# Opening of a fused decoder stack: one transfer for the rows, context first on the second queue, and the query bias by products of one column

**Trace summary.** The page is one execution under the profiler, slowest core; times in us unless marked ns, Lnnn a source line. Parts: engine busy times, 40 slices in busy tenths (PEclk is TensorE's granted clock), DMA queues, the critical chain, the costliest instruction groups (busy, mean ns, idle before and its releaser), DMA issues.

```text
span 198.2 us, 3572 instructions; the slowest of 8 cores (195.7 to 198.2 us)
## 1 busy us (share of the span) xinstructions
PE 175.9 (89%) x1266; PEld 141.0 (71%) x1266; DVE 114.5 (58%) x298; ACT 98.7 (50%) x287; POOL 32.9 (17%) x45
## 2 busy tenths in 40 slices
PE   8799989989699999999977999889969888799882
PEld 2688666657599879998955979777548445578841
DVE  4062798854500367749994667669995199822031
ACT  2153499852575055562170572536980269617510
POOL 8504200008000001356682000000000200000000
PEclk9999999999999999999999999999999999999999
DMA  4714578999991084000000000000000000000000
GB/s 96 219 41 119 119 189 205 317 328 336 335 345 77 0 251 175 3 0 2 0 0 3 2 0 0 3 0 0 0 0 3 0 5 0 2 3 0 0 0 26
DMA packets 5666, 15.88 MB, mean 80 GB/s; under 512 B 866, under 2 KB 3570, under 8 KB 4882
## 3 DMA queue, kind: packets, MB, share of 16 engines
q1 hardware_dynamic: 5360, 15.34, 25.4%
q10 hardware_dynamic: 290, 0.33, 0.6%
HBM read 14.94 MB, written 0.72 MB: 79 GB/s over the span
## 4 chain that ended last, share of the span: by engine, by line
PE 64%; DVE 16%; ACT 9%; issue 5%; DMA 3%; POOL 1%; SPq 1%; DVEq 0%; POOLq 0%; ACTq 0%
PE bank L724 28%; PE bank L909 6%; ACT AREA L1181 5%; PE bank L889 5%; PE bank L731 4%; DMA W<-wts 3%; PE bank L692 2%; PE bank L961 2%; PE bank L1007 2%; DVE AREA L1454 2%; PE bank L863 2%; DVE SP L1556 2%; PE bank L763 2%; PE bank L880 2%; DVE AREA L1457 1%
## 5 line engine op out<-in xcount | busy, mean ns | idle before, releaser
L724 PE MATMUL bank<-AREA,W 128*128 128x128 f32 x288 | 35.0, 278 | 1.3 <-ACT AREA L1192 0.7
L724 PEld LDWEIGHTS bank<-AREA,W 128*128 128x128 f32 x288 | 33.2, 192 | 2.8 <-DVE AREA L1481 1.1
L889 PE MATMUL bank<-CON,AREA 128*128 128x128 f32 x128 | 19.6, 278 | 4.2 <-ACT AREA L1181 4.1
L889 PEld LDWEIGHTS bank<-CON,AREA 128*128 128x128 f32 x128 | 14.0, 140 | 9.8 <-issue 9.3
L724 PE MATMUL bank<-Y,W 128*128 128x128 f32 (+1 forms) x120 | 17.0, 293 | 2.3 <-DVE Y L1421 2.0
L1181 ACT ACTIVATE AREA<-AREA,NM 128x256 f32<-128x256 f32 x32 | 15.9, 501 | 6.2 <-DVE NM L1457 6.0
L724 PEld LDWEIGHTS bank<-Y,W 128*128 128x128 f32 x120 | 14.9, 191 | 5.7 <-DVE Y L1421 2.8
L1146 ACT ACTIVATE Y<-AREA 128x256 f32<-128x256 f32 x12 | 5.0, 416 | 27.7 <-DVE AREA L1403 27.7
L1181 ACT ACTIVATE AREA<-bank,NM 128x256 f32<-128x256 f32 x32 | 14.8, 478 | 3.7 <-DVE NM L1445 3.7
L692 PE MATMUL bank<-IDLE 128*128 128x512 bf16 x52 | 15.1, 423 | 1.0 <-DVE IDLE L1293 1.0
L909 PE MATMUL bank<-AREA,VP 128*32 128x128 f32 (+1 forms) x192 | 14.8, 312 | 0.0
(11 more groups left out here) (189 smaller groups left out, 307.7 us busy)
## 6 DMA issues: line engine op xcount, KB each, us to landing
W<-wts SPq DMA_DIRECT2D x2, 2048.0 KB, 12.3
W<-wts SPq DMA_DIRECT2D x2, 768.0 KB, 14.7
W<-wts SPq DMA_DIRECT2D x1, 1536.0 KB, 28.6
W<-wts SPq DMA_DIRECT2D x1, 1280.0 KB, 20.4
W<-wts SPq DMA_DIRECT2D x1, 1152.0 KB, 17.4
W<-wts SPq DMA_DIRECT2D x1, 1024.0 KB, 24.1
W<-wts SPq DMA_DIRECT2D x2, 256.0 KB, 5.6
SP<-con SPq DMA_DIRECT2D x1, 512.0 KB, 15.3
```

What stands on the lines that cost most here:

```text
L724: last = pe.matmul(ps[:, mt * n:(mt + 1) * n], wt(name, kt, m0 + mt * P, m0 + (mt + 1) * P), rhs(kt), start=(kt == 0 and not opened), stop ...
L889: last = pe.transpose(ps[:, kt * S + i * R:kt * S + (i + 1) * R], PR[:, (BEFORE[k] + v) % HEADS, i, kt * P:(kt + 1) * P], ident)
```

**Starting point.**

- time, median of 2 runs: 200.11 us (199.75 to 200.48)
- the profiled execution's own time: 200.01 us
- its span, slowest core (core 7): 198.2 us
- spans of cores 0 to 7: 198.0, 197.4, 197.0, 195.7, 196.7, 196.4, 197.4, 198.2 us
- PE busy: 175.9 us (89%)
- DVE, ACT, POOL busy: 114.5 (58%), 98.7 (50%), 32.9 us (17%)
- share of the chain that ended last: PE 64%, DVE 16%, ACT 9%, issue 5%, DMA 3%
- 16 DMA engines, queue q1 / q10: 25.4% / 0.6% of their time

**Reference program.**

```python
x = layer_norm(hidden_states, ln1_w, ln1_b)            # D = 256
q = (x @ q_w + q_b).reshape(B, LQ, H, HD)              # H = 16 heads, HD = 16
k = (encoder_hidden_states @ k_w + k_b).reshape(B, LK, H, HD)
v = (encoder_hidden_states @ v_w + v_b).reshape(B, LK, H, HD)
scores = jnp.einsum('bhqd,bhkd->bhqk', q, k) * (1.0 / np.sqrt(HD))
...
attn = jax.nn.softmax(scores, axis=-1)
```

**Patch.**

- The two transfers of the rows (one for each stream) become one with one semaphore. On the second queue (ScalarE's) the context goes ahead of the constants.
- Opening order: 11 idle matmuls in place of 9, then both averages, then the first key tile, then both variances.
- The query bias: after the variances, and ahead of the second key tile, four products of weights with one column of the norm's bias (`fold_bias`, used later in the kernel already) go to a bank of their own. VectorE adds them to the query bias and scales a copy (`bias_put`). The matmuls of 256 columns that did this in the query banks are gone; ScalarE and VectorE add the bias when they empty the banks.
- The factor -HD^-0.5 of the first query tile moves into the selection columns: GpSimd scales where it copied. The second query tile is scaled when its bank is emptied, as before.

```diff
-    out = [("table", LOG_EXP), ("warm", 9), ("center", 0, 0), ("k", 0, 0), ("center", 1, 0), ("key_mask",), ("k_split", 0, 0)] + each(("rstd", 0))
-    out += [("k", 0, 1), ("q_bias", 0), ("k_split", 0, 1), ("bias_put", 0)] + split("q", 0) + [("masks",), ("q_stack", 0, 0), ("v", 0)]
+    out = [("table", LOG_EXP), ("warm", 11)] + each(("center", 0)) + [("k", 0, 0), ("key_mask",), ("k_split", 0, 0)] + each(("rstd", 0))
+    out += [("fold_bias", 0), ("bias_put", 0), ("k", 0, 1), ("k_split", 0, 1)] + split("q", 0) + [("masks",), ("q_stack", 0, 0), ("v", 0)]
...
-FOLDED = {0: (), 4: ("qkv1", 2 * DT), 5: ("q2", DT)}
+FOLDED = {0: ("q0", DT), 4: ("qkv1", 2 * DT), 5: ("q2", DT)}
...
-            for s in range(STREAMS):
-                sp.dma_start(stream(X, s), xT[:, :, s]).then_inc(rows_loaded[s], 16)
+            sp.dma_start(X[:, :, :, :], xT).then_inc(rows_loaded, 16)
...
-            def bias_of_queries(tile):
...
-                pe.matmul(ps[:, 0:S], ident, vcol("q0_b", tile).to_broadcast([P, S]), start=True, stop=False)
-                for kt in range(DT):
-                    pe.matmul(ps[:, 0:S], wt("q0", kt, tile * P, (tile + 1) * P), vcol("ln0_b", kt).to_broadcast([P, S]), start=False, stop=False)
...
+            act.dma_start(C[:, :, :], cT).then_inc(context_loaded, 16)
             act.dma_start(CON[:, 0:CEARLY], con[:, 0:CEARLY]).then_inc(const_loaded, 16)
-            act.dma_start(C[:, :, :], cT).then_inc(context_loaded, 16)
...
             def queries(k, tile):
+                act.wait_ge(query_bias_ready, k + 1)
                 if k:
-                    act.wait_ge(query_bias_ready, k)
...
-                biased(("q", k, tile), QUERIES, k, tile, columns(k), 0.0, -float(HD) ** -0.5)
+                if tile == 0:
+
+                    biased(("q", k, tile), QUERIES, k, tile, columns(k), vcol("q0_b"), 1.0)
+                    return
+                biased(("q", k, tile), QUERIES, k, tile, columns(k), QB[:, k, tile:tile + 1], -float(HD) ** -0.5)
...
-                    dve.scalar_tensor_tensor(rest, ps[:, 0:S], -float(HD) ** -0.5, parts[0], ALU.mult, ALU.subtract).then_inc(drain_sem(key), 1)
+                    dve.scalar_tensor_tensor(rest, ps[:, 0:S], vcol("q0_b"), parts[0], ALU.add, ALU.subtract).then_inc(drain_sem(key), 1)
...
-                last = pool.tensor_copy(SELECT[:, c, :, g * HD:(g + 1) * HD], ident.rearrange("p (r h) -> p h r", h=HPT))
+                last = pool.tensor_scalar(SELECT[:, c, :, g * HD:(g + 1) * HD], ident.rearrange("p (r h) -> p h r", h=HPT), -float(HD) ** -0.5, None, ALU.mult)
```

More of the change, by code:

```diff
@@ L464, in per_stream @@
             return [sem(f"{name}_{s}") for s in range(STREAMS)]
-        rows_loaded = per_stream("rows_loaded")
+        rows_loaded = sem("rows_loaded")
         norm_squared, norm_rstd, norm_scaled = per_stream("norm_squared"), per_stream("norm_rstd"), per_stream("norm_scaled")
@@ L716, in weights_there, with linear @@
                 pe.wait_ge(chunk_loaded[WPLACE[name][0]], 16)
-            def linear(key, name, rhs, n=R, kts=DT, m0=0, mts=DT, opened=False):
+            def linear(key, name, rhs, n=R, kts=DT, m0=0, mts=DT):
                 weights_there(name)
-                ps = bank(key) if opened else open_bank(key)
+                ps = open_bank(key)
                 for mt in range(mts):
@@ L724, in linear @@
                         last = pe.matmul(ps[:, mt * n:(mt + 1) * n], wt(name, kt, m0 + mt * P, m0 + (mt + 1) * P), rhs(kt),
-                                         start=(kt == 0 and not opened), stop=(kt == kts - 1))
+                                         start=(kt == 0), stop=(kt == kts - 1))
                 close_bank(key, last)
@@ L768, in values @@
                 values_of(("v", k), key_rows(k), *kv_weight[k][1])
-            def bias_of_queries(tile):
[L772 to L775, removed]
-                pe.matmul(ps[:, 0:S], ident, vcol("q0_b", tile).to_broadcast([P, S]), start=True, stop=False)
-                for kt in range(DT):
-                    pe.matmul(ps[:, 0:S], wt("q0", kt, tile * P, (tile + 1) * P), vcol("ln0_b", kt).to_broadcast([P, S]), start=False, stop=False)
             def queries(k, tile):
                 if k == 0:
-                    if tile:
-                        bias_of_queries(tile)
                     for s in range(STREAMS):
@@ L792, in queries @@
                     rhs, n = lambda kt: Y[:, kt, OWN, :], R
-                if k == 0:
-                    linear(("q", 0, tile), "q0", rhs, n=n, m0=tile * P, mts=1, opened=True)
-                    return
                 linear(("q", k, tile), q_weight[k], rhs, n=n, m0=tile * P, mts=1)
@@ L808, in center @@
                 else:
-                    pe.wait_ge(rows_loaded[s], 16)
+                    pe.wait_ge(rows_loaded, 16)
                 average(("mean", s, n), *(norm_in[n][:, t, s, :] for t in range(DT)))
@@ L1071, in adapt_out @@
                 close_bank(("delta",), last)
-            stages = dict(warm=warm, busy=busy, q_bias=bias_of_queries, fold_bias=fold_bias, k=keys, v=values, center=center, rstd=rstd, q=queries, k_stack=stack_keys, q_stack=stack_queries, burst=burst, att=att, weigh=weigh, inverse_turn=inverse, proj=proj, fc=fc, mlp_out=mlp_out,
+            stages = dict(warm=warm, busy=busy, fold_bias=fold_bias, k=keys, v=values, center=center, rstd=rstd, q=queries, k_stack=stack_keys, q_stack=stack_queries, burst=burst, att=att, weigh=weigh, inverse_turn=inverse, proj=proj, fc=fc, mlp_out=mlp_out,
                           lora=lora, lowrank=lowrank, mixed=mixed, decay=decay, ruk_sum=ruk, scan=scan, hcenter=hcenter, hrstd=hrstd, rwkv_out=rwkv_out,
@@ L1304, in bias_put @@
             def bias_put(n):
[L1305 to L1315, removed]
+                name, mts = FOLDED[n]
+                key, at = ("bias", n), VPLACE[name + "_b"]
+                ps = take(key)
+                if n == 4:
+                    dve.wait_ge(masks_loaded, MASK_LOADS * 16)
+                    dve.tensor_tensor(VB[:, 1, :], ps[:, halves[1]], VB[:, 1, :], ALU.add)
+                dve.tensor_tensor(VEC[:, at:at + mts], ps[:, 0:mts], VEC[:, at:at + mts], ALU.add).then_inc(drain_sem(key), 1)
+                dve.wait_ge(*emptied(key))
+                dve.tensor_scalar(QB[:, {0: 0, 4: 1, 5: 2}[n], :], VEC[:, at:at + DT], -float(HD) ** -0.5, None, ALU.mult).then_inc(query_bias_ready, 1)
                 if n < 5:
@@ L1353, in keys_by_parity @@
                 if k == 1:
-                    dve.wait_ge(query_bias_ready, 1)
+                    dve.wait_ge(query_bias_ready, 2)
                 for e in range(2):
@@ L1397, in center @@
                 if n == 0:
-                    dve.wait_ge(rows_loaded[s], 16)
+                    dve.wait_ge(rows_loaded, 16)
                 if n > 4:
```

**Effect.** The kernel now needs 1.2% less time.

The changed kernel takes 197.65 us (median of 11 runs, 197.23 to 198.82), the kernel before 200.39 us beside it. The ratio is 0.9878, with a 95% interval of 0.9849 to 0.9907: faster by 1.2%, in the forecast range and 0.05 us from the point.

What follows compares the result with a forecast made beforehand. The prediction took the chain from the first key weights' load through TensorE's work to bound the kernel; bias 0.4 and 0.3, order 0.5 and clock 1.3 us summed to 2.5 us, giving 197.6 us, range 196.0 to 199.3.

Steps and rivals of the forecast that it cites:

- what the opening saves reaches the end: Behind the first queries, attention and MLP are a TensorE chain with weights in time, so the opening's saving reaches the end.
- Nearly whole: How much of the opening's saving, 2.5 us in sum, was claimed to reach the kernel's end.
- The bias matmuls: In the opening, two blocks of about 1.3 us on TensorE give way to short passes: 0.4 us plus 0.3 us saved.
- the block ahead of the first queries: Bias matmuls on the path before the first queries give way to eight short passes of 0.9 us: 0.4 us saved.
- the block ahead of the second tile: Bias matmuls before the second query tile, half hidden behind the split of the first: 0.3 us saved.
- Order of averages and keys: In the opening, both averages go ahead of the first keys, so the second variance no longer trails: 0.5 us saved.
- The clock: Two more idle matmuls in the opening raise slow cores' TensorE rate early (60%): 1.3 to 2.5 us, mean 1.3 us.
- The way it could have been slower: In the opening, late rows and longer warm-up start averages at 7 us or later at the low clock: 201 us.
- The sum: Over the whole kernel, 1.2 us plus 1.3 us for the clock: 2.5 us saved.

**Why the forecast was right, and which of its steps were not.**

**The cause.** The kernel is 1.2% faster (197.65 against 200.39 us, ratio 0.9878) because TensorE starts the first queries 2.7 us sooner (mean of eight cores, 11.16 against 13.83 us). This comes from the opening's transfers, its order of averages and keys and its idle matmuls together; no gain from the new query bias was seen. With the old bias matmuls left in and all else changed, the first queries started at 10.96 us, and cores whose granted clock stayed up (undisturbed cores, below) had a mean span of 194.55 us, against 194.77 us for the full change and 196.36 us before. With the new bias alone the ratio was 1.0002 (0.9964 to 1.0041).

**That what the opening saves reaches the end.** Right for most of it. Means of eight cores: 2.67 us at the first queries, 2.39 us at the first scores, 2.05 us at the first projection, 2.04 us at the end (197.10 to 195.06 us). Nothing was lost behind the attention, since that is a chain of TensorE work whose weights are there. "Nearly whole" missed a loss of 0.6 us: 0.3 us before the first scores, in the split of the first query tile (5.53 to 5.84 us from the first queries to the first scores, and 6.25 us on a core whose clock dipped there, where it was 5.41 us), and 0.3 us inside the attention. There the second query tile goes through DRAM, and its store is issued behind three restacking transfers of the keys. On core 4 the tile was ready 1.5 us before its store was issued at 17.07 us; in the kernel before, with the same order of issues, 0.5 us. TensorE then waited at the scores of the first head of the second tile, up to 0.92 us. With the store ahead of those issues no core waited. Core 3 shows both: it gained 2.1 us at the queries, 1.7 us at the scores, 0.6 us at the projection and 0.4 us in its span.

**The bias matmuls, forecast at 0.7 us.** This step failed: the gain was nothing. It was put as 0.4 us for the block ahead of the first queries and 0.3 us for the block ahead of the second tile, half hidden behind the split of the first (half of 1.3 us would have been 0.65 us).

The forecast took TensorE's own work for the path to the first queries. In the changed kernel that path ends on VectorE, which scales the rows: on seven of eight cores the queries start 0.1 us after its last step, and on four of them TensorE has waited 0.84 to 0.87 us for it. So the 0.4 us only lengthened that wait, and the mean from first keys to first queries was 4.51 us with the new bias and 4.41 us with the old bias put back. In the old opening the 0.4 us ahead of the queries are there: on two cores with the same start of the keys the queries came at 12.16 us with the new bias and at 12.55 us with the old.

They went again in the split of the first query tile. With the new bias alone its last step took 0.85 us and not 0.43 us on all eight cores, at the same time as GpSimd's split of the keys, and on the two cores just named the scores started 0.11 us later than with the old bias. In the changed kernel this step took 0.42 to 0.43 us on all eight cores, yet the way from the first queries to the first scores was longer there too, by 0.12 us on five of eight: ScalarE's first step, which now adds the bias, takes 0.47 us and not 0.38 us, and VectorE's next takes 0.48 us and not 0.42 us. The block ahead of the second tile had run almost wholly while TensorE would have waited for this split; with it gone the wait is there to be seen, 1.65 us with the new bias alone and 1.19 us on the slowest core of the changed kernel.

The Trainium skill, on the page "SBUF — State Buffer", section "SBUF: two separate sides", says that VectorE and GpSimd share a pair of ports under an exclusive lock, which also binds a VectorE operation with two inputs in SBUF while GpSimd reads SBUF. The doubled step has just that form, and the trace agrees in that it is held up. It ended 0.28 us after GpSimd's operation (15.59 against 15.31 us), less than the 0.43 us that it takes alone, so a full block is not shown.

The scale moved into the selection columns was put at nothing, and the traces point to a price. GpSimd takes 3.8 to 4.2 us to write them and not 2.2 to 2.3 us. On the six cores where it was still writing when VectorE scaled the rows, those four steps took 1.29 to 1.45 us; on the two where it had all but ended, and on all eight with the old bias and the plain copy, 1.13 to 1.14 us. So it was too with the old transfers put back, where the constants come first and GpSimd had ended on all eight cores. The scale was not put back by itself, so that this is the cause rests on the overlap.

**Order of averages and keys, forecast at 0.5 us.** Too small. The changed kernel with the old number of idle matmuls and with the bias part still had a mean undisturbed span 1.4 us under the kernel before (194.99 against 196.36 us). The forecast counted only the variance that no longer trails. It left out that the rows' single issue lets the first key weights be issued at 1.17 us and not at 2.1 us; with the old transfers put back (the rows in two, the constants ahead of the context) the first keys started 0.9 us later and the mean undisturbed span was 0.5 us longer. The order without the transfers was not run alone, so how the rest divides between the order and what it does to the clock stays open.

**The clock, forecast at 1.3 us.** Right in the mechanism, too large in size. The first keys ran at the higher level on one core of eight before and on all eight after; with the two idle matmuls alone on seven of eight. That alone was worth 0.8 us (ratio 0.9962, 0.9933 to 0.9991), and 0.5 us on undisturbed cores. Taking them out of the changed kernel cost 1.1 us on the slowest core by the ratios, whose intervals overlap, but 0.2 us on undisturbed cores: six of eight cores were at the higher level with 9 of them too. That the new order brings this about, by leaving fewer gaps, was not shown apart. The Trainium skill says on the page "TensorE: Matmul & The Clock Gate", section "What's actually happening", that the lower rate is the default state and activity releases it; the idle matmuls, whose results are not used, do just that here.

**The way it could have been slower.** The fear was that the whole of the rows lands late and the longer warm-up delays the averages. They started at 4.9 to 6.3 us, against 5.4 to 6.5 us before: sooner by 0.4 us in the mean of the eight cores, though later by 0.35 to 0.8 us on three of them.

**The sum.** 2.5 us were forecast and 2.7 us measured between the medians (2.4 us by the ratio). That it fits so closely is luck: 0.7 us for the bias did not come, the clock gave less than its 1.3 us, and order and transfers, put at 0.5 us, gave more.

**What to carry to other kernels.**

A matmul taken away ahead of a wait only makes the wait longer: see first what the engine will stand waiting for once the work is gone, and time that chain (here the rows' scaling on VectorE, then the split on ScalarE and VectorE). Work moved to GpSimd is not free if VectorE is on the path at that time. In an opening, count the issue time of each transfer on its queue, and let TensorE go from idle matmuls into real work without a gap; both moved the first keys more than the arithmetic did. When one path gets shorter, look at the in-order queue that serves the next one, because a store whose data now come earlier may stand longer behind the issues ahead of it (1.5 us and not 0.5 us here).

**What the hardware showed beyond that.**

The granted clock of the records does not always show the lower level at the start. On core 7 before, in the stretch in which the four key matmuls took 2.05 us, PEclk reads 1.00:

```profile
8.00:10.00 2.00, 2.00 (x8) 1.73 (x7) 0.00 (x0) 0.41 (x1) 0.00 (x0) 1.00 0.52 184
```

On core 6 the same four matmuls took 2.05 us with PEclk at 0.50: that core had been at the higher level for the averages (0.68 us at 6.47 us, after 1.95 us without work) and had fallen again. At the start the level has to be read from durations (2.05 against 1.03 to 1.10 us for the same four matmuls).

A dip of the granted clock to 0.50 is not rare. In 30 runs of the kernel before, 71 of 240 core spans had a mean granted clock of 0.993 or less, and these were 1.2 us longer (197.60 against 196.36 us); in the changed kernel it was 10 of 96. The slowest of eight cores is often one of them, so a change of a few tenths of a us is better judged by the mean of the cores without a dip.
